# A two-layer graph kernel: the stage between the two adjacency products regrouped, and one set of loads moved

### Which function is being tuned?

```python
# layer 0
hidden = x @ W0 + b
x1 = layernorm(x + (adj != 0) @ hidden / column_sums(adj != 0)[:, None])

# layer 1 (hyperbolic): the middle of the kernel computes XW from x1
mx = x1 @ W1
XW = tanh(norm(mx) / norm(x1) * artanh(norm(x1))) * mx / norm(mx)
gamma = 2 / (1 - sum(XW * XW))
two_mean = (adj @ (gamma * XW)) / (adj @ (gamma - 1))
a_mean = two_mean / (1 + sqrt(1 - sum(two_mean ** 2)))
y = expmap0(relu(logmap0(scalar_mul(sum(adj, -1), a_mean))))
out = layernorm(x1 + y)
```

### What does the change do?

The loads of `x` for the residual, 4 MB in four transfers issued in a row after chunk 12, are issued one at a time behind the chunks 24, 30, 36 and 42, and the load of `W1` behind chunk 50. VectorE adds a block's low parts one chunk earlier in its list. The residual and the layer norm of x1 go by four tiles in place of eight. The transposes and dense products of two tiles share one PSUM bank and one eviction of 512 columns; TensorE has them between the quarters of the chunks 56 to 62, transposes after the first two quarters and dense products after the last two. The logarithm is taken once for the tiles 0 to 27 and once for 28 to 31, in place of five times. The middle of the tiles 24 to 27 moves ahead of the end of the first product, and that of 28 to 31 into chunk 3 of the second. The second buffer of transposed rows is the place of `W0`. The list of each engine is reordered to this.

```diff
@@ -35,7 +35,8 @@
 SERIES_BELOW = 0.25
 SERIES = [2.0 / (2 * n + 1) for n in range(6)]
 
-FIRST = [(0, 8), (8, 16), (16, 24), (24, 28), (28, 32)]
+LENGTHS = [(0, 28), (28, 32)]
+WEIGHTS = [(0, 8), (8, 16), (16, 24), (24, 28), (28, 32)]
 SECOND = [(0, 8), (8, 16), (16, 24), (24, 28), (28, 32)]
 
 
...
@@ -87,6 +88,7 @@
         acc = banks[:, 0:C, :]
         p_rows = banks[:, C:C + 2, :]
         p_dense = banks[:, C + 2:C + 4, :]
+        x1T = [x1T_sb[:, :], w0_sb[:, :, :].rearrange("p k n -> p (k n)")]
 
         w0_landed = sem("w0_landed")
         bias_landed = sem("bias_landed")
@@ -155,12 +157,13 @@
                 load_xT(q)
             for n in range(RAW, CHUNKS):
                 load_chunk(n)
-                if n == 12:
-                    sp.wait_ge(dense_done, T)
-                    for g in range(4):
-                        sp.dma_start(x_again[:, 8 * g:8 * (g + 1), :].rearrange("p (q c) f -> p q (c f)", c=C),
-                                     x_rows[:, 2 * g:2 * (g + 1), :]).then_inc(x_landed[g], 16)
-                if n == 20:
+                if n >= 24 and n % 6 == 0 and n < 48:
+                    g = (n - 24) // 6
+                    if g == 0:
+                        sp.wait_ge(dense_done, T)
+                    sp.dma_start(x_again[:, 8 * g:8 * (g + 1), :].rearrange("p (q c) f -> p q (c f)", c=C),
+                                 x_rows[:, 2 * g:2 * (g + 1), :]).then_inc(x_landed[g], 16)
+                if n == 50:
                     sp.dma_start(w1_sb[:, :, :], w1.rearrange("(k p) n -> p k n", p=P)).then_inc(w1_landed, 16)
             for n in range(CHUNKS, 2 * CHUNKS):
                 load_chunk(n)
...
@@ -196,23 +199,21 @@
                 pool.wait_ge(pow_arg, Asked.made)
                 pool.tensor_tensor(dst, src, exponent, ALU.pow).then_inc(pow_done, 1)
 
-            def spread_roots(g):
-                at = slice(*FIRST[g])
+            def spread_roots(q):
+                at = slice(C * q, C * (q + 1))
                 power(roots[:, :, at], spread[:, :, at], exponents[:, :, at])
 
             def length(g):
-                at = slice(*FIRST[g])
+                at = slice(*WEIGHTS[g])
                 power(one["mx_norm"][:, at], one["mx_square"][:, at], halves[:, 0, at])
 
             pool.wait_ge(const_ready, 3)
-            spread_roots(0)
-            spread_roots(1)
+            for q in range(Q - 1):
+                spread_roots(q)
             length(0)
-            spread_roots(2)
             length(1)
-            spread_roots(3)
             length(2)
-            spread_roots(4)
+            spread_roots(Q - 1)
             length(3)
             length(4)
...
@@ -265,23 +266,28 @@
                     wait_tile(b, c)
                     act.activation(nodes[:, t, :], acc[:, c, 0:F], ACT.Copy).then_inc(hi_stored, 1)
 
-            def store_x1T(t):
-                act.wait_ge(x1_transposed, t + 1)
-                act.wait_ge(mx_done, t - 1) if t > 1 else None
-                act.activation(x1T[:, t % 2, :], p_rows[:, t % 2, 0:F], ACT.Copy).then_inc(x1T_stored, 1)
-
-            def store_mx(t):
-                act.wait_ge(mx_done, t + 1)
-                act.activation(mx[:, t, :], p_dense[:, t % 2, 0:F], ACT.Copy).then_inc(mx_stored, 1)
-                act.wait_ge(mx_stored, 2 * t + 1)
-                act.activation(junk[:, :], p_dense[:, t % 2, 0:F], ACT.Square,
-                               accum_out=one["mx_ss"][:, t:t + 1]).then_inc(mx_stored, 1)
-
-            def middle(first, end):
-                for t in range(first, end):
-                    store_x1T(t)
-                    if t > 0:
-                        store_mx(t - 1)
+            def store_x1T(u):
+                act.wait_ge(x1_transposed, u + 1)
+                if u > 1:
+                    act.wait_ge(mx_done, u - 1)
+                act.activation(x1T[u % 2], p_rows[:, u % 2, :], ACT.Copy).then_inc(x1T_stored, 1)
+
+            def store_mx(u):
+                act.wait_ge(mx_done, u + 1)
+                act.activation(mx[:, 2 * u:2 * u + 2, :], p_dense[:, u % 2, :].rearrange("p (a f) -> p a f", a=2),
+                               ACT.Copy).then_inc(mx_stored, 1)
+                for h in range(2):
+                    act.wait_ge(mx_stored, 3 * u + h + 1)
+                    act.activation(junk[:, :], p_dense[:, u % 2, h * F:(h + 1) * F], ACT.Square,
+                                   accum_out=one["mx_ss"][:, 2 * u + h:2 * u + h + 1]).then_inc(mx_stored, 1)
+
+            def middle(q, between):
+                if q > 0:
+                    store_mx(2 * q - 1)
+                store_x1T(2 * q)
+                convert(between)
+                store_x1T(2 * q + 1)
+                store_mx(2 * q)
 
...
@@ -316,58 +322,41 @@
                 convert(n)
                 if n % Q == 1 and n > Q:
                     store_high(n // Q - 1)
-            convert(CHUNKS - 6)
             warm(ACT.Ln)
-            middle(0, 4)
-            convert(CHUNKS - 5)
-            middle(4, 8)
-            store_mx(7)
-            convert(CHUNKS - 4)
-            function(slice(0, 8), ACT.Ln, ACT.Tanh)
-            store_x1T(8)
-            middle(9, 12)
-            convert(CHUNKS - 3)
-            function(slice(0, 8), ACT.Tanh, ACT.Ln)
-            middle(12, 16)
-            store_mx(15)
-            convert(CHUNKS - 2)
-            for q in range(2):
-                act.wait_ge(scale_ready, 1)
-                high_features(q)
-            function(slice(8, 16), ACT.Ln, ACT.Tanh)
-            store_x1T(16)
-            middle(17, 20)
-            convert(CHUNKS - 1)
-            function(slice(8, 16), ACT.Tanh, ACT.Ln)
-            middle(20, 24)
-            store_mx(23)
-            convert(CHUNKS)
+            for q in range(4):
+                middle(q, CHUNKS - 6 + q)
+            function(slice(*LENGTHS[0]), ACT.Ln, ACT.Tanh)
+            middle(4, CHUNKS - 2)
+            function(slice(*WEIGHTS[0]), ACT.Tanh, None)
+            function(slice(*WEIGHTS[1]), ACT.Tanh, None)
+            act.wait_ge(scale_ready, 1)
+            high_features(0)
+            middle(5, CHUNKS - 1)
             act.wait_ge(scale_ready, 2)
+            high_features(1)
             high_features(2)
+            middle(6, CHUNKS)
+            function(slice(*WEIGHTS[2]), ACT.Tanh, None)
             high_features(3)
+            store_mx(2 * 7 - 1)
             convert(CHUNKS + 1)
             store_high(Q - 1)
-            function(slice(16, 24), ACT.Ln, ACT.Tanh)
-            store_x1T(24)
-            middle(25, 28)
-            store_mx(27)
-            function(slice(16, 24), ACT.Tanh, ACT.Ln)
-            convert(CHUNKS + 2)
             act.wait_ge(scale_ready, 3)
             high_features(4)
+            convert(CHUNKS + 2)
             high_features(5)
+            function(slice(*WEIGHTS[3]), ACT.Tanh, ACT.Ln)
             convert(CHUNKS + 3)
-            function(slice(24, 28), ACT.Ln, ACT.Tanh)
-            function(slice(24, 28), ACT.Tanh, ACT.Ln)
             act.wait_ge(scale_ready, 4)
             high_features(6)
+            function(slice(*LENGTHS[1]), ACT.Ln, ACT.Tanh)
             convert(CHUNKS + 4)
-            store_x1T(28)
-            middle(29, 32)
-            store_mx(31)
+            store_x1T(14)
+            store_x1T(15)
+            store_mx(14)
             convert(CHUNKS + 5)
-            function(slice(28, 32), ACT.Ln, ACT.Tanh)
-            function(slice(28, 32), ACT.Tanh, ACT.Ln)
+            store_mx(15)
+            function(slice(*WEIGHTS[4]), ACT.Tanh, ACT.Ln)
             act.wait_ge(scale_ready, 5)
             high_features(7)
...
-            def chunk0(n):
+            def chunk0(n, between):
                 b, q = divmod(n, Q)
                 pe.wait_ge(ring_ready, n + 1)
                 if b == 0:
@@ -423,11 +412,13 @@
                         last = pe.matmul(acc[:, i, :], ring[:, n % RING, c, i * P:(i + 1) * P],
                                          feats[:, C * q + c, 0:2 * F],
                                          start=(q == 0 and c == 0), stop=(q == Q - 1 and c == C - 1))
-                    if q == Q - 1 and i < C - 1:
+                    if i == C - 1:
+                        last.then_inc(chunk_done, 1)
+                    elif q == Q - 1:
                         last.then_inc(tile_done, 1)
-                return last
-
...
-            def transpose_x1(t):
-                pe.wait_ge(x1_ready, t + 1)
-                if t > 1:
-                    pe.wait_ge(x1T_stored, t - 1)
-                for k in range(KT):
-                    last = pe.transpose(p_rows[:, t % 2, k * P:(k + 1) * P], nodes[:, t, k * P:(k + 1) * P], ident[:, :])
+                    between(i)
+
+            def transpose_x1(u):
+                pe.wait_ge(x1_ready, 2 * u + 2)
+                if u > 1:
+                    pe.wait_ge(x1T_stored, u - 1)
+                for h in range(2):
+                    for k in range(KT):
```

(153 more changed lines are left out.)

### Where does the old version spend its time?

The page is one execution under the profiler, slowest core; times in us unless marked ns, Lnnn a source line. Parts: engine busy times, 40 slices in busy tenths (PEclk is TensorE's granted clock), DMA queues, the critical chain, the costliest instruction groups (busy, mean ns, idle before and its releaser), DMA issues.

```text
span 633.8 us, 9357 instructions
## 1 busy us (share of the span) xinstructions
PE 562.8 (89%) x3392; PEld 499.9 (79%) x3392; DVE 340.2 (54%) x1294; ACT 380.8 (60%) x573; POOL 68.3 (11%) x69
## 2 busy tenths in 40 slices
PE   6999299999999999999766868999999999999950
PEld 5878278888888888777545757999999999999940
DVE  3796685959595869838626632005501460147455
ACT  2654335565556455578892777567856785687721
POOL 2560000000000000202102000001200210112011
PEclk9999889999999999999896978999999999999985
DMA  8979997668594959000021326886777678768720
GB/s 309 388 277 413 388 363 292 266 265 330 201 378 169 388 194 391 8 2 0 2 71 63 133 72 244 294 283 260 302 274 266 265 276 291 270 236 324 263 104 33
DMA packets 22558, 148.06 MB, mean 234 GB/s; under 512 B 2416, under 2 KB 3056, under 8 KB 6128
## 3 DMA queue, kind: packets, MB, share of 16 engines
q1 hardware_dynamic: 22512, 147.47, 62.2%
HBM read 143.26 MB, written 4.19 MB: 233 GB/s over the span
## 4 chain that ended last, share of the span: by engine, by line
PE 75%; DVE 8%; DMA 6%; ACT 6%; issue 4%; POOL 0%; POOLq 0%; DVEq 0%; SPq 0%; ACTq 0%
PE banks L423 30%; PE banks L445 19%; PE banks L447 18%; DMA raw<-in_adj_cols_dram 5%; PE banks L466 5%; DVE marks L531 4%; ACT feats L289 2%; ACT ring L254 1%; PE banks L407 1%; DVE feats L657 1%; PE banks L458 1%; DMA wide<-in_x_cols_dram 1%; DVE nodes L522 1%; ACT L232 1%; ACT x1T L271 1%
## 5 line engine op out<-in xcount | busy, mean ns | idle before, releaser
L445 PE MATMUL banks<-feats,ring 128*128 128x260 f32 x1024 | 248.7, 286 | 15.1 <-DVE nodes L540 10.5
L423 PE MATMUL banks<-feats,ring 128*128 128x512 f32 x1024 | 241.3, 397 | 12.3 <-DVE nodes L540 12.2
L447 PE MATMUL banks<-feats,ring 128*128 128x256 f32 x1024 | 247.6, 283 | 0.0
L423 PEld LDWEIGHTS banks<-feats,ring 128*128 128x128 f32 x1024 | 193.4, 189 | 57.8 <-issue 13.1
L445 PEld LDWEIGHTS banks<-feats,ring 128*128 128x128 f32 x1024 | 195.5, 191 | 16.2 <-issue 10.9
L447 PEld LDWEIGHTS banks<-feats,ring 128*128 128x128 f32 x1024 | 195.7, 191 | 0.1
L254 ACT ACTIVATE ring<-marks 128x2048 fp32r<-128x2048 uint8 x64 | 122.5, 1914 | 103.1 <-PE banks L423 99.9
L531 DVE TENSOR_SCALAR_CACHE_REDUCE marks<-raw 128x512 uint8<-128x512 f32 x256 | 158.8, 681 | 31.7 <-DMA raw<-in_adj_cols_dram 18.2
L254 ACT ACTIVATE ring<-raw 128x2048 fp32r<-128x2048 f32 x64 | 121.4, 1910 | 51.5 <-PE banks L447 51.5
L724 DVE COPY alpha<-wide 128x8 f32<-128x8 f32 (+1 forms) x5 | 0.8, 169 | 102.7 <-ACT junk L298 102.7
L466 PE MATMUL banks<-w_sb,x1T 128*128 128x256 f32 x128 | 37.9, 424 | 12.1 <-ACT x1T L271 12.1
(11 more groups left out here) (101 smaller groups left out, 323.4 us busy)
## 6 DMA issues: line engine op xcount, KB each, us to landing
raw<-in_adj_cols_dram SPq DMA_DIRECT2D x128, 1024.0 KB, 5.0
wide<-in_x_cols_dram SPq DMA_DIRECT2D x8, 512.0 KB, 14.1
wide<-in_x_dram SPq DMA_DIRECT2D x4, 1024.0 KB, 11.6
out_dram<-nodes SPq DMA_DIRECT2D x8, 512.0 KB, 8.4
w_sb<-in_w_dram SPq DMA_DIRECT2D x2, 256.0 KB, 4.0
bias_sb<-in_bias_dram SPq DMA_DIRECT2D x1, 128.0 KB, 6.9
```

The lines of the kernel that those rows point to most:

```text
L423: last = pe.matmul(acc[:, i, :], ring[:, n % RING, c, i * P:(i + 1) * P], feats[:, C * q + c, 0:2 * F], start=(q == 0 and c == 0), stop=(q ...
L445: pe.matmul(acc[:, i, 0:G], columns, feats[:, t, F:FW], start=(t == 0), stop=False)
L447: last = pe.matmul(acc[:, i, 0:F], columns, feats[:, t, 0:F], start=False, stop=(t == T - 1))
```

### How long did it take before?

| | |
|---|---|
| median of 3 runs | 636.35 us (636.23 to 637.06) |
| the profiled execution | 635.99 us, its span 633.8 us |
| TensorE matmul busy | 562.8 us, 89% of the span |
| VectorE busy | 340.2 us, 54% |
| ScalarE busy | 380.8 us, 60% |
| GpSimd busy | 68.3 us, 11% |
| DMA | 148.06 MB, mean 234 GB/s |
| chain that ended last | PE 75%, DVE 8%, DMA 6%, ACT 6%, issue 4% |

### What did the forecast say?

TensorE was taken to set the end where the change acts. The sum was 636.35 - 13.5 - 5.5 - 5 - 2 + 3.5, about 614 us, 8 times in 10 between 605 and 623.

### What happened to the run time?

The kernel now needs 5.9% less time.

The changed kernel takes 599.06 us (median, 598.35 to 599.32), the kernel before 636.6 us beside it: ratio 0.9408 with a 95% interval of 0.9392 to 0.9425, 37.5 us less. The profiled span went from 633.8 to 596.6 us. The predicted 614 us, with a range of 605 to 623, was too slow by 15 us; the direction was right.

A forecast was written before the change was run, and what follows sets the result against it.

The forecast's parts named there:

- The wait at the second block: Start of the first product's second block: TensorE's 12 us wait gone, plus about 1.5 us of half-clock restart, 13.5 us less.
- The middle: the step that failed: Between the products: partial gain on TensorE's 25.6 us idle from 300 to 400 us; 5.5, 5 and 2 off, 3.5 added.
- TensorE's wait at the end of the first product: Around the first product's end: 5.5 us off 10.5 us idle, by tiles 24 to 27 ahead and fewer logarithms and switches.
- its waits behind it: Behind the first product's end: 5 us off TensorE's 9.7 us idle, by tiles 24 to 27 ahead and fewer logarithms.
- short waits on evictions: In the middle between the products: TensorE's short waits on evictions shrink, 2 us less.
- a new wait of the first transposes: Inside chunk 56: transposes start while VectorE still works on four tiles of residuals and statistics, then normalises; 3.5 us more.
- The way to the other side: Chunks 60 to 62 and before first features: TensorE waits for ScalarE's in-order list, doubling 25.6 us idle; about 640 us, slower 0.03.

### Why was the prediction right in direction and 15 us short?

The kernel went from 636.6 to 599.1 us, where 614 us were forecast. The main cause is that TensorE, which sets the end, no longer stands idle at two places. 14.2 us come from the start of the first product's second block. 23 us come from the middle between the products, where its idle time fell from 28.3 to 12.2 us and its busy time, for the same matmuls, from 321.7 to 314.6 us. Here the middle's stretch runs from the last store of the first product's seventh block to the last matmul of the second product.

- **The wait at the second block: right, cause and size.** Forecast: the 4 MB of x, queued ahead of adjacency chunks, make TensorE wait 12.2 us and restart at half clock, 13.5 us in all. The traces give 14.2 us. With the loads moved alone the kernel took 627.0 us: 9.7 us less, of 10.3 us gained at this place, so the gain does stay to the end. With VectorE's sums a chunk earlier alone it took 635.3 us, 1.5 us less. The loads are the main part, and on top of them the earlier sum is worth 3.9 us by the traces: VectorE then has one chunk less to mark before TensorE may go on.
- **The middle: the step that failed.** The forecast counted idle time alone: 5.5 us off TensorE's wait at the end of the first product, 5 us off its waits behind it and 2 us for short waits on evictions, less 3.5 us for a new wait of the first transposes, 9 us in all. It was 23 us. TensorE's waits from 238 to 400 us, in the kernel before and then in the changed one:

```profile
PE banks L466 <- ACT x1T L271: 12.1, 10, 6.4
PE banks L445 <- DVE nodes L540: 10.5, 1, 10.5
PE banks L445 <- ACT ring L254: 4.6, 3, 3.1
PE banks L458 <- DVE nodes L577: 1.0, 1, 1.0
```

```profile
PE banks L452 <- DVE nodes L572: 4.6, 1, 4.6
PE banks L436 <- ACT ring L255: 4.4, 2, 2.4
PE banks L462 <- ACT x1T_sb L273: 1.9, 2, 1.3
PE banks L436 <- DVE nodes L536: 1.2, 1, 1.2
```

- **Its idle terms: too small but for one.** The wait for VectorE's sums ahead of the second product fell from 10.5 to 1.2 us, 9.3 us where 5.5 were forecast. Waits on evictions ahead of the second product fell by 3.4 us (5.3 to 1.9), where 2 were forecast. Those for ScalarE behind its start fell by 7.0 us (11.4 to 4.4), where 5 were forecast. Only the new wait was right: the first transposes wait 4.6 us, 3.6 more than before. Together 16.1 us in place of 9.
- **The term that was missing.** TensorE's busy time was put at nothing, and fell by 7.1 us. In the stretches with a lowered clock it was granted 0.88 and 0.86 before (38.1 and 53.9 us long), and 0.95 and 0.92 after (34.4 and 40.4 us); the rest of the middle ran at 1.00. A clock under 1.00 in these rows is time at 1.2 in place of 2.4 GHz. An estimate from these lengths and clocks is at most 12 us lost to the lower clock before and at most 5 us after (less, since TensorE was idle for a part of it), so the clock can be most of the 7.1 us. The other piece is the matmuls of the middle themselves, which no longer wait for one another's evictions. Before, the transposes and dense products of four tiles took 5.5 us (268.2 to 273.7 us in the chain), 0.4 us of it a wait for the first eviction. After, they take 4.3 us, by these two rows of the chain, each of which comes twice in a chunk. How the 7.1 us divide between the two was not parted.

```profile
260.88 0.44 PE banks L452 x4
...
263.62 1.73 PE banks L462 x8
```

- **By stretches.** Up to the second product the time fell by 8.3 us, and from there to its last matmul by 15.0 us. The work of four tiles, worth 4.3 us, moved from the second stretch to the first, so like for like it is 12.6 and 10.7 us, against forecasts of 4 and 5. The moved work itself gains nothing in sum.
- **Which part of the regrouping did it.** Undone one at a time in the changed kernel: five logarithms in place of two, with the lists arranged for them, cost 5.9 us, the tiles 24 to 27 back in the second product 3.8 us, the matmuls behind the chunk in place of between its quarters 2.3 us, evictions of 256 in place of 512 columns 0.2 us, which is nothing. Undone together they cost 17.8 us, and the second product's stretch was as long as before (270.8 us against 271.6). So these four parts are most of the 23 us. Together they cost more than the 12.2 us of their sum, by 2.7 to 5.6 us depending on the measure; that there is such a surplus is likely, its size is open. In the traces it lies in TensorE's busy time, which only the four together bring back to what it was (321.8 us), with a granted clock of 0.83 behind the start of the second product against 0.92. The last 5 us of the middle's 23 lie before the second product, and go with the layer norms by four tiles and the new order of the lists; these two were not tried apart. The trace shows one piece: the first transposes start 5.5 us after the last store of the block in place of 8.4 us.
- **The way to the other side** (ScalarE's single logarithm and tanh calls, met in order, double TensorE's idle time) did not happen. In the changed kernel the chain runs mostly through ScalarE from about 289 us up to the second product, so the mechanism was the right one; but fewer logarithms made that list shorter, and so the effect had the other sign.

The chain shows what a switch of ScalarE's function table costs here: the load, a small call, and the next conversion right behind.

```profile
326.36 1.28 ACT L233
327.65 0.20 ACT warm L233
327.86 1.81 ACT ring L255
```

Six loads less are 7.7 us of ScalarE (25.7 to 18.0 us). Six loads more, with three logarithms more, cost 5.9 us of the kernel's time. The Trainium skill, "ScalarE: Activation LUTs", section "What ACT_TABLE_LOAD costs", gives about 1283 ns for the load, which agrees with the 1283 ns here, and adds about 1380 ns of drain. No such gap is in these rows; worked out from the page's 2.66 us for a switch, an estimate for the six is 16 us, and the measurement decides. The Trainium skill, "Perfetto Trace Analysis", section "Optimizing Scalar/DVE Operations", says that grouping into larger operations can help if the engine is saturated. Here, with ScalarE busy for 19.8 of the 20 us from 300 to 320 us, it gave 0.2 us, which is nothing clear of noise: a 512-column eviction takes 0.49 us of the chain and one of 256 columns 0.28 us.

### What carries over to other kernels?

Where an engine that sets the end has idle time in a stage, count beside the idle time what ran at the lower clock, and matmuls that wait for one another's evictions; here the idle time was 16 of the 23 us that the middle gave back. Work that moves from one stage to the next is a loss in the one and a gain in the other, and is no term of the sum. Bulk loads that nothing needs for long belong behind the stretch in which the queue is full, one at a time, and a sum that gates the next block belongs ahead of the optional work in its engine's list; the second was worth 1.5 us by itself and 3.9 us behind the first. Parts of a schedule undone one at a time need not add up to their worth together: undo them together once, and compare the idle and the busy time of the engine that sets the end, each by itself.

### What did the runs show of the hardware?

- The x loads took 8.3 us from issue to landing (median of four) when spread, against 11.6 us in a row, and the first product hid them: TensorE had no wait between 110 and 238 us, at 324 GB/s from 100 to 200 us against 281 before.
- After an idle stretch of 12 us TensorE came back at a granted clock of 0.50, which is 1.2 GHz (78 to 82 us, kernel before). In the changed kernel, with a wait of 4.6 us at the first transposes, the clock was still 0.70 from 252 to 256 us: a wait much shorter than the first also cost clock.
